# FFN one step later, value projections in the odd steps, rope ahead of the unit copies, three-pass FFN products

**Profile.** The page is one execution under the profiler, slowest core; times in us unless marked ns, Lnnn a source line. Parts: engine busy times, 40 slices in busy tenths (PEclk is TensorE's granted clock), DMA queues, the critical chain, the costliest instruction groups (busy, mean ns, idle before and its releaser), DMA issues. The chain is left out here.

```text
span 5334.8 us, 132589 instructions
## 1 busy us (share of the span) xinstructions
PE 4819.3 (90%) x45920; PEld 3473.5 (65%) x45920; DVE 4277.2 (80%) x9809; ACT 3556.0 (67%) x11157; POOL 2650.6 (50%) x2510
## 2 busy tenths in 40 slices
PE   7999999988989989898899989898999989899996
PEld 4666666656666666666666666666666666666664
DVE  7878888877888788887878787887878788787886
ACT  3444444446777777777777777777777777777775
POOL 5555555545545455454545454445444545454542
PEclk9999999999999999999999999999999999999997
DMA  1000000001111111111111111111111111111111
GB/s 45 3 3 3 3 3 3 0 19 46 42 41 42 40 50 43 44 39 43 48 43 40 42 42 49 41 41 42 41 41 51 42 41 42 41 46 41 41 39 51
DMA packets 106091, 188.71 MB, mean 35 GB/s; under 512 B 20064, under 2 KB 26976, under 8 KB 105056
## 3 DMA queue, kind: packets, MB, share of 16 engines
q1 hardware_dynamic: 105440, 180.50, 12.8%
HBM read 25.23 MB, written 4.19 MB: 6 GB/s over the span
## 5 line engine op out<-in xcount | busy, mean ns | idle before, releaser
L735 POOL TENSOR_TENSOR pr<-pr,rs 128x384 f32<-128x384 f32 x768 | 634.8, 827 | 1793.0 <-DVE rs L1210 1793.0
L1038 ACT ACTIVATE pr<-SB,nms,inv 128x96 f32<-128x96 f32 x3072 | 1279.3, 426 | 275.8 <-DVE nms L1196 264.9
L719 POOL TENSOR_TENSOR rot<-rot,t 128x512 f32<-128x512 f32 x768 | 999.2, 1301 | 7.5 <-DVE t L1128 7.5
L775 PE MATMUL Q<-whi,xs_hi 128*128 128x512 f32 x1152 | 657.4, 571 | 150.6 <-ACT vt L986 139.0
L1004 ACT ACTIVATE sq<-Q 128x512 f32<-128x512 f32 x768 | 459.6, 598 | 486.4 <-PE Q L777 483.8
L1189 DVE TENSOR_REDUCE SB<-SB 128x4 f32<-128x384 f32 x768 | 429.9, 560 | 348.0 <-PE SB L805 347.9
L1038 ACT ACTIVATION_READ_ACCUMULATOR pr<-SB,nms,inv 128x1 f32 x3072 | 609.0, 198 | 0.0
L819 PE MATMUL OB<-prT,v 96*64 96x64 f32 x12288 | 536.1, 231 | 0.6 <-issue 0.6
L791 PE MATMUL TB<-ident,rot 128*128 128x128 f32 x3072 | 529.0, 297 | 2.9 <-POOL rot L724 2.9
L348 PE MATMUL OB<-probsT,vg 128*128 128x512 f32 x1024 | 529.6, 600 | 0.0
L1126 DVE TENSOR_TENSOR rot<-Q,tab 128x512 f32<-128x512 f32 x768 | 522.4, 680 | 5.8 <-ACT sq L1004 5.8
(11 more groups left out here) (141 smaller groups left out, 10136.8 us busy)
## 6 DMA issues: line engine op xcount, KB each, us to landing
v<-vt SPq DMA_DIRECT2D x384, 192.0 KB, 2.6
v<-vt SPq DMA_DIRECT2D x384, 128.0 KB, 2.4
v<-vt SPq DMA_DIRECT2D x288, 64.0 KB, 2.0
stage<-in_next SPq DMA_DIRECT2D x47, 224.0 KB, 2.9
v<-vz SPq DMA_DIRECT2D x96, 64.0 KB, 2.0
fw<-in_fw SPq DMA_DIRECT2D x6, 537.0 KB, 4.6
wo<-in_wo SPq DMA_DIRECT2D x6, 512.0 KB, 4.9
x_scratch<-x1s SPq DMA_DIRECT2D x8, 256.0 KB, 2.0
```

The lines of the kernel that those rows point to most:

```text
L719: pool.tensor_tensor(rot[:, c, :], rot[:, c, :], t2[:, c % 2, :], ALU.add).then_inc(S["rot0"], 1)
L735: pool.tensor_tensor(pr[:, k % 2, :, :], pr[:, k % 2, :, :], rs[:, k % 2, :].unsqueeze(2).to_broadcast([P, 4, KEYS]), ALU.mult).then_inc(S ...
L775: pe.matmul(dst, hi, whi[:, cols], start=True, stop=False)
L1038: nc.scalar.activation(pr[:, k % 2, unit, :], SH[:, h, j * KEYS:(j + 1) * KEYS], ACT.Exp, bias=nms[:, k % 2, unit:unit + 1], scale=inv[:, ...
```

**Starting point.**

- median of 3 runs: 5335.17 us (5328.25 to 5339.69)
- the profiled execution: 5336.55 us
- its span: 5334.8 us
- PE busy: 4819.3 us (90%)
- DVE busy: 4277.2 us (80%)
- ACT busy: 3556.0 us (67%)
- POOL busy: 2650.6 us (50%)
- mean granted clock of TensorE: 0.964
- steps of the second block from 2000 to 4000 us: 376.5 (84.9 us per iteration of 16)

**Computes.**

```python
def ffn_layer(x, g, bln, W1, b1, W2, b2):
    mu = x.mean(-1, keepdims=True)
    var = ((x - mu) ** 2).mean(-1, keepdims=True)
    xn = (x - mu) / jnp.sqrt(var + 1e-05) * g + bln
    hg = xn @ W1 + b1                      # 128 -> 682
    a, gate = jnp.split(hg, 2, -1)
    return a * jax.nn.gelu(gate, approximate=False) @ W2 + b2
...
for i in range(DEPTH):                     # DEPTH = 6
    x = attn_layer(shift_tokens(x), Wqkv[i], q_scale[i], k_scale[i], Wo[i]) + x
    x = ffn_layer(shift_tokens(x), ln_g[i], ln_b[i], W1[i], b1[i], W2[i], b2[i]) + x
```

**Patch.** The FFN's work moves: the layer norm's transposes from step 4 to 5, the gate products from 5-7 to 6-8, the GELU from 9 to 11, the other products from 9-11 to 11-13, the last one from 12 to 14, the addition from 13 to 15; on VectorE the norm's statistics go from the end of step 3 to the beginning of step 4. W1 and the normalised input are split into a high and a low float32r part (W1 once per layer on GpSimd, the input on ScalarE and VectorE), and each product is made of three float32r passes in place of one float32 one. The units use the banks Q0, Q1, Q1, Q0, the value halves Q0 and Q1, and the value projections stand in the odd steps. On VectorE rope comes ahead of the copy of the transposed unit, and in step 10 VectorE takes the copy of the transposed probabilities from ScalarE. Left out below: semaphore names, the prologue before the first iteration (changed alike), the order of two DMAs, one wait of the input's transposes.

```diff
--- before.py
+++ after.py
...
         S0, S1 = SB[:, 0:512], SB[:, 512:1024]
+        UNIT = (Q0, Q1, Q1, Q0)
+        VALUE = (Q0, Q1)
...
                             copy_in((it + 2) % BATCH, base)
+                        elif k == 2 and it % BATCH == 1:
+                            layer = layer_of(it)
+                            pool.wait_ge(S["fw"], 16 * (layer + 1))
+                            at_least(pool, S["aa"], base - 16)
+                            pool.tensor_copy(w1_p[0][:, :], fw[:, 0:2 * HID]).then_inc(S["w1h"], 1)
+                        elif k == 3 and it % BATCH == 1:
+                            pool.wait_ge(S["w1h"], layer_of(it) + 1)
+                            pool.tensor_tensor(w1_p[1][:, :], fw[:, 0:2 * HID], w1_p[0][:, :],
+                                               ALU.subtract).then_inc(S["w1l"], 1)
...
                     lo = isk * INNER + half * 512
-                    exact_product((Q0, Q1)[c % 2][:, :], xsT, WINDOW + t * P, P, parity, lo).then_inc(S["qk"], 1)
+                    exact_product(UNIT[c][:, :], xsT, WINDOW + t * P, P, parity, lo).then_inc(S["qk"], 1)
...
                 def project_v(t, half, parity, xsT):
-                    exact_product(Q1[:, :], xsT, WINDOW + t * P, P, parity, 2 * INNER + half * 512).then_inc(S["vm"], 1)
+                    exact_product(VALUE[half][:, :], xsT, WINDOW + t * P, P, parity, 2 * INNER + half * 512).then_inc(S["vm"], 1)
...
                     lo, m = HCH[i]
-                    pe.matmul(YB[0:m, :], fw[:, first_col + lo:first_col + lo + m], xnT[:, :], start=True,
+                    cols = slice(first_col + lo, first_col + lo + m)
+                    pe.matmul(YB[0:m, :], w1_p[0][:, cols], xn_p[0][:, :], start=True, stop=False)
+                    pe.matmul(YB[0:m, :], w1_p[0][:, cols], xn_p[1][:, :], start=False, stop=False)
+                    pe.matmul(YB[0:m, :], w1_p[1][:, cols], xn_p[0][:, :], start=False,
...
                             xsT, tt = (xs0, 0) if t == 3 else (xs1, t + 1)
-                            at_least(pe, S["rope"], n - 1)
                             if c % 2:
-                                pe.wait_ge(S["vev"], 8 * it + 3 + k // 2)
+                                pe.wait_ge(S["vev"], 8 * it + 2 + k // 2)
+                            else:
+                                pe.wait_ge(S["rope"], n)
...
                             transpose_unit(n - 2, (k + 2) % 4)
-                        if front and c % 2 == 0:
+                        if front and c % 2:
...
                             if k == 2 and (tail or last):
-                                pe.wait_ge(S["xr"], base - 4)
+                                pe.wait_ge(S["xw"], base - 16)
...
                                 pe.wait_ge(S["xr"], base + 4 * (t - 1))
-                            elif k == 6:
-                                pe.wait_ge(S["ge"], base - 12)
-                            elif k == 10:
-                                pe.wait_ge(S["u"], base - 12)
                             else:
-                                pe.wait_ge(S["xw"], base)
+                                pe.wait_ge(S[{6: "xnT", 10: "ge", 14: "u"}[k]], base)
...
                                       start=False, stop=True).then_inc(S["sh"], 16)
-                        elif k == 4:
+                        elif k == 5:
...
                             last_mm.then_inc(S["xnt"], 16)
-                        elif k in (5, 6, 7):
-                            i = k - 5
+                        elif k in (6, 7, 8):
+                            i = k - 6
+                            if i:
+                                pe.wait_ge(S["ge"], base - 16 + 4 * i)
+                            elif not tail:
+                                pe.wait_ge(S["xr"], base + 4)
                             if i == 0:
-                                pe.wait_ge(S["fw"], 16 * (layer_of(it - 1) + 1))
-                                pe.wait_ge(S["xnT"], base)
-                            elif i == 1 and not tail:
-                                pe.wait_ge(S["xr"], base + 4)
+                                pe.wait_ge(S["w1l"], layer_of(it - 1) + 1)
+                                pe.wait_ge(S["xnl"], base)
+                            hidden(i, HID, S["gate"])
+                        elif k in (11, 12, 13):
+                            i = k - 11
+                            if i:
+                                pe.wait_ge(S["u"], base - 16 + 4 * i)
+                            elif tail:
+                                pe.wait_ge(S["ge"], base)
                             else:
-                                pe.wait_ge(S["ge"], base - 16 + 4 * i)
-                            hidden(i, HID, S["gate"])
-                        elif k in (9, 10, 11):
-                            i = k - 9
-                            if i == 0:
-                                pe.wait_ge(S["ge"], base)
-                            elif i == 1 and not tail:
                                 pe.wait_ge(S["xr"], base + 8)
-                            else:
-                                pe.wait_ge(S["u"], base - 16 + 4 * i)
                             hidden(i, 0, S["aa"])
-                        elif k == 12:
+                        elif k == 14:
+                            if not tail:
+                                pe.wait_ge(S["xr"], base + 12)
...
                 for c in range(4):
-                    at_least(pe, S["rope"], c - 1)
                     if c % 2:
-                        pe.wait_ge(S["vev"], c // 2 + 1)
+                        at_least(pe, S["vev"], c // 2)
+                    else:
...
                             layernorm_rstd(nc, mv, eps, log_var, rstd, ln_f[1], ln_f[2], ln_f[3], base - 16, 16)
-                        elif k == 5 and not first:
+                        elif k == 6 and not first:
...
                                                  scale=fw[:, FW_G:FW_G + 1]).then_inc(S["xnT"], 16)
-                        elif k == 9 and not first:
+                            act.wait_ge(S["xnT"], base)
+                            nc.scalar.copy(xn_p[0][:, :], xnT[:, :]).then_inc(S["xnh"], 16)
+                        elif k == 11 and not first:
...
                             nc.scalar.copy(xs[:, :, 0:DIM // 2], xa[:, :, 0:DIM // 2]).then_inc(S["xf"], 16)
-                        if front and c % 2 == 0:
+                        if front and c % 2:
                             value_copy(it, t + 1, c // 2)
-                        if not (first and k == 0) and not (tail and k > 0):
+                        if not (first and k == 0) and not (tail and k > 0) and k != 10:
...
                     if k == 2 and not ends:
+                        shifted_low(base)
+                    elif k == 6 and not ends:
                         split_high(it)
-                    elif k == 3 and not ends:
+                    elif k == 8 and not ends:
+                        split_low(it)
+                    elif k == 10 and not ends:
                         split_table(it)
-                    elif k == 5 and not ends:
-                        split_low(it)
...
                         return
-                    if k in (6, 7, 8):
-                        i = k - 6
+                    if k == 4:
+                        dve.wait_ge(S["sh"], base)
+                        dve.tensor_copy(xs[:, :, DIM // 2:DIM],
+                                        YB[:, 0:256].rearrange("p (t c) -> p t c", t=TILES)).then_inc(S["xsd"], 16)
+                        dve.wait_ge(S["xsd"], base)
+                        dve.wait_ge(S["xf"], base)
+                        layernorm_stats(dve, lambda j: xs[:, j, :], stats, mv, ln_f[0], ln_f[1], base - 16, 16)
+                    elif k == 5:
+                        dve.wait_ge(ln_f[3], base)
+                        for j in range(TILES):
+                            dve.tensor_scalar(xs[:, j, :], xs[:, j, :], mv[:, j, 0:1], rstd[:, j:j + 1],
+                                              ALU.subtract, ALU.mult).then_inc(S["xn"], 4)
+                    elif k in (7, 8, 9):
+                        i = k - 7
...
                                           ALU.add).then_inc(S["ge"], (4, 4, 8)[i])
-                    elif k in (10, 11, 12):
-                        i = k - 10
+                    elif k in (12, 13, 14):
+                        i = k - 12
...
                                                  op0=ALU.add, op1=ALU.mult).then_inc(S["u"], (4, 4, 8)[i])
-                    elif k == 13:
+                    elif k == 15:
...
                                               ALU.mult).then_inc(S["nms"], 1)
+                        if front:
+                            rope(n, (t + 1) % TILES, c, layer_of(it + 1) if t == 3 else layer_of(it))
...
                             unit_copy(n - 2, ((k + 2) // 4) % TILES, (k + 2) % 4)
-                        if front:
```

(47 more changed lines are left out.)

**Outcome.** New time over old: 0.9763, so faster.

The kernel after takes 5207.8 us (median of 4 runs, 5206.81 to 5210.53) against 5335.31 us before: ratio 0.9763, 95% interval 0.9746 to 0.9780. That is 127.5 us, or 2.7 us for each of the 47 iterations that carry an FFN. The prediction had 235 us and 5.0 us.

What follows compares the result with a forecast made beforehand. TensorE was taken to set the time, with VectorE close behind. Of 10.4 us gained per iteration half comes back and 5 us stay, 47 times, 235 us: 5335 - 235 = 5100 us, range 4980 to 5260.

Steps and rivals of the forecast that it cites:

- The layer norm's wait and the low clock behind it go: End of step 4: TensorE's 2.85 us wait for normalised rows and the half-level clock behind it go, 6.0 us per iteration.
- The wait for the value copy goes: Odd steps: projections' wait for the value copy on ScalarE goes through a bank freed two steps earlier, 2.8 us each.
- Three passes save 0.27 us per product: FFN products: three passes take 0.86 us where a single product took 1.13 us; six products give 1.6 us per iteration.
- Half is given back: Even steps: VectorE's some 4 us and later unit copy make waits; half the gain is lost, 5 us per iteration stay.
- The way to the other side: Eight odd steps: later unit copy makes 1.4 us gaps, low clock returns, 11 us per iteration, about 5365 us; slower 0.08.

**Why the prediction came out as it did.**

The prediction said 5100 us, with 4980 to 5260 us; measured were 5207.8 us against 5335.3 us before. Direction and range held, the range by its width: the gain was 2.7 us per iteration of 16 steps where 5.0 us were forecast. Of 10.4 us per iteration that were to go, half was to come back, and that half was not added up from terms; 7.7 us came back.

The main cause of the measured outcome is two moves. The FFN one step later gave 69 us when it was made alone (5263.9 us; with it the copy of the transposed probabilities in step 10 went to VectorE, which was not tried by itself). Nearly all of that was the granted clock, 60 of the 63 us between the profiled executions (the time lost to the clock is estimated as the span times one less the mean clock): the 2.85 us wait for the layer norm went, and the one of 2.3 us that took its place, at the head of step 5, was followed by the low level less often. A second long wait, 1.82 us for the exponentials in step 10, became one of 1.17 us in step 12. The value projections in the odd steps with the other bank order gave another 1.08%, 58 us, on top of it. With these two moves the ratio to the kernel before was 0.9760, with the whole change 0.9763: the three-pass products (28 us lost) and rope ahead of the unit copy (24 us gained) cancel.

Step by step:

- *The layer norm's wait and the low clock behind it go, 6.0 us per iteration.* This is the step that failed in size: alone it brought 69 us, 1.5 us per iteration, since neither went for good. VectorE's statistics and normalisation were moved ahead of the row maximum of steps 4 and 5, where they delay all that follows. With the FFN moved alone the wait for the value copy rose from 65.4 to 101.1 us in 2000 us; in the full change four normalising instructions, 2.18 us together, stand in step 5 and end in a wait of 1.84 us at the head of step 6, and the low clock still followed 15 of 24 such waits. With nearly all of the normalisation left out of the kernel after, that wait was 0.59 us in the iteration looked at, the mean clock 0.990 and the time 5107.6 us, 100 us less.
- *The wait for the value copy goes, 2.8 us per iteration.* The mechanism was right: it is gone, and it came back when this part alone was undone. The size was not: added to the later FFN the part brought 58 us, 1.2 us per iteration, because the steps now wait for VectorE (81.5 us in 2000 us where the value copy had 101.1 us). Undone from the full change it cost 145 us, so its worth depends on what else is in the kernel, the order of rope and copy above all or the passes; no run separates these.
- *Three passes save 0.27 us per product, 1.6 us per iteration.* This step failed in its sign. The 1.13 us read for one float32 product included time that the next matmul's record covers too. From the start of the product to the second pass of the next projection it is 1.20 us with one pass and 1.03 us with three, so 0.17 us per product and 1.0 us per iteration. Without the clock the saving is there (33 us). But with three passes 120 us were lost to the clock, with one pass 62 us, and the kernel with one pass is 12 us faster (5195.8 us, intervals overlapping; 28 us, intervals apart, between the two kernels that have the unit copy first). A run that kept the work of making the high and low parts and used one pass took 5199.7 us with a clock of 0.985, so it is the passes on TensorE and not the extra work elsewhere.
- *Half is given back, since VectorE's fixed work bounds the even steps and the unit copy comes later.* VectorE's fixed work was read rightly (0.851 of the time in iterations of 82.3 us are 70 us, as forecast), and the new wait of 4.2 us per iteration does stand at the heads of even steps, five of them. But it doesn't come from the order of rope and copy. With the copy put back ahead of rope TensorE waited as often, 121 times in 2000 us, 95.5 in place of 100.7 us, for rope instead; and the kernel took 5231.6 us, 24 us more. So rope first was a gain where a cost was forecast, and the gain is clock: less the lost clock, the kernel with the copy first is the shorter one by 17 us.
- *The way to the other side* had eight waits of over 1.3 us with the low clock back; there were five of 0.83 us on average. One of them was over 1.3 us, and with it the low clock did come back.

The clock is the thread through all of this: 192 us are lost to it before, and between 51 and 157 us in the variants. The table has the waits of TensorE of over 1.3 us from 2000 to 4000 us, and how many of them were followed by the low level (a mean granted clock below 0.8 in the 3 us behind the wait; it was 0.5 to 0.77 there, or 1.00).

| kernel | waits of over 1.3 us | followed by the low level |
|---|---|---|
| before | 23 of 2.85 us for the layer norm | 21 |
| before | 24 of 1.82 us for the exponentials in step 10 | 6 |
| before, FFN one step later | 24 of 2.3 us | 17 |
| the same, values in the odd steps | 24 of 1.90 us | 8 |
| after, unit copy ahead of rope | 24 of 1.90 us | 20 |
| after | 24 of 1.85 us | 15 |
| after, one pass in place of three | 24 of 1.85 us | 2 |
| after, one pass, parts kept | 24 of 1.85 us | 4 |
| after, normalisation left out | none | |

Windows of the kernel after around two of these waits (columns: stretch, length, busy us of PE, PEld, DVE, ACT, POOL, granted clock, DMA share, GB/s):

```profile
3043.18:3050.00 6.82, 5.68 (x63) 4.58 (x64) 5.15 (x13) 5.79 (x17) 4.16 (x5) 1.00 0.23 59
```

```profile
3120.00:3124.00 4.00, 2.86 (x31) 2.10 (x29) 3.97 (x9) 1.10 (x5) 1.34 (x2) 1.00 0.01 2
3124.00:3128.00 4.00, 3.25 (x23) 2.11 (x24) 2.38 (x7) 2.98 (x11) 2.22 (x2) 0.59 0.30 71
```

The wait that ends at 3124.75 us has 1.85 us and the clock behind it is low. The wait that ended at 3043.18 us, at the same place one iteration earlier, has 1.84 us and the clock stayed at 1.00. The Trainium skill says in "TensorE: Matmul & The Clock Gate", section "What's actually happening", that the array's clock is halved or full depending on how busy TensorE has been recently. The trace agrees as far as it goes: the low level followed many of the waits of 1.8 us and more, and with the normalisation left out, where no wait had 1.3 us, the clock was 1.00 from 2000 to 4000 us. With waits of one length at one place, three passes in place of one took the low level from 2 to 15 of 24 iterations. Whether that comes from the passes' length, from their kind, or from the other waits of the iteration, which also differ (100.7 and 89.0 us in 2000 us), and why one of two equal waits in one kernel is followed by the low level and the other not, no run here shows.

**What to carry to other kernels.**

When an operation is moved one step later so that one engine need not wait for it, look at what it now stands in front of on its own engine: here the layer norm left TensorE's path at the end of step 4 and entered it again ahead of the row maximum. Read a stall together with the granted clock behind it, since removing a wait of 2 us can be worth more in clock than in time, and a form of TensorE's products that saves work (here by 33 us) can lose more than that in clock (58 us) while the wait stays. And when two operations of one engine are both needed by the same waiter, look at the wait's length and not at the releaser's name: swapping them here changed the name, left the wait at 95.5 for 100.7 us, and still moved the time by 24 us through the clock.

**What the runs showed of the hardware.**

Two instructions of VectorE took over four times as long where they ran beside an addition of GpSimd. The normalising instruction (128x128 in and out of SBUF) took 332 ns at least, 335 ns at the median and 1415 ns at most in the kernel after. Its mean went from 337 to 602 ns, so one of each four is the long one, and in the iteration at 3038 us the four took 2.18 us and ran beside GpSimd's addition of 1.28 us, which started 0.05 us after the first of them. The change also moved an instruction the other way: the multiplication that fills the rope table now stands in step 10 and not in step 3. First the kernel before, then the kernel after (groups of instructions from 2000 to 4000 us: busy us, mean ns of one, idle before):

```profile
L1102 DVE TENSOR_TENSOR tab<-ctab,stage 128x128 f32<-128x128 f32 x23 | 28.5, 1238 | 0.0
```

```profile
L1188 DVE TENSOR_SCALAR xs<-xs,mv,rstd 128x128 f32<-128x128 f32 x96 | 52.2, 602 | 0.0
...
L1121 DVE TENSOR_TENSOR tab<-ctab,stage 128x128 f32<-128x128 f32 x24 | 6.8, 283 | 0.0
```

The slow multiplication at 2994.83 us started 0.17 us behind an addition of GpSimd of 1.27 us; the fast one at 2071.75 us started 0.05 us ahead of one of 1.37 us. So 1.0 us per iteration was gained on the one instruction and 1.1 us lost on the other, and only the lost one lay ahead of a wait of TensorE. The Trainium skill describes this in "SBUF — State Buffer", section "Who interferes with whom": VectorE and GpSimd have one pair of SBUF ports in common, an exclusive lock that whoever issues first holds for the whole instruction, and a copy or tensor_scalar of VectorE in a two-port mode takes it, while an instruction with two inputs in SBUF contends for it with a GpSimd instruction that reads SBUF. These rows agree with it; no run here moved GpSimd's instruction away to test it.
